# The order of set-up work and of the first two steps in a graph network with an FFN behind it

**Trace summary.** How to read it: one execution, slowest core, us unless ns; L and a number is a source line. 1 busy time by engine, 2 the same in 40 slices (tenths; PEclk the granted TensorE clock), 3 DMA queues, 4 the chain that set the end, 5 groups by cost and what they waited for, 6 DMA issues and landing times.

```text
span 485.9 us, 9933 instructions
## 1 busy us (share of the span) xinstructions
PE 444.4 (91%) x3484; PEld 326.7 (67%) x3484; DVE 398.2 (82%) x1113; ACT 305.2 (63%) x653; POOL 360.6 (74%) x379
## 2 busy tenths in 40 slices
PE   4889799999999999999999999999999999938863
PEld 3455476677777767686868686868686766826652
DVE  5777888989798888888888887878787766689995
ACT  2575656667675757585858575757585858437830
POOL 4567888878787878787878787878787865116884
PEclk9989999999999999999999999999999999988986
DMA  7964746856675957594749394748353313101995
GB/s 256 276 142 121 195 67 153 152 153 152 131 174 136 169 126 171 120 185 100 192 82 234 64 229 77 184 76 187 61 148 47 84 34 67 24 0 19 203 234 236
DMA packets 112848, 66.34 MB, mean 137 GB/s; under 512 B 103952, under 2 KB 104848, under 8 KB 110752
## 3 DMA queue, kind: packets, MB, share of 16 engines
q1 hardware_dynamic: 111472, 60.97, 53.7%
q0 software_dynamic: 1296, 4.72, 5.2%
q10 hardware_dynamic: 32, 0.03, 0.0%
HBM read 27.43 MB, written 13.11 MB: 83 GB/s over the span
## 4 chain that ended last, share of the span: by engine, by line
PE 73%; DVE 14%; issue 4%; POOL 4%; ACT 3%; DMA 1%; SPq 1%; DVEq 0%; POOLq 0%; ACTq 0%
PE banks L1093 11%; PE banks L1220 6%; PE banks L1221 5%; PE banks L1164 5%; PE banks L1147 5%; PE banks L1166 5%; PE banks L1165 5%; PE banks L1182 5%; PE banks L1183 5%; PE banks L1172 5%; PE banks L1174 5%; PE banks L1173 5%; PE banks L1148 5%; DVE r_parts L1054 3%; DVE H L1050 2%
## 5 line engine op out<-in xcount | busy, mean ns | idle before, releaser
L407 POOL TENSOR_TENSOR r_parts<-h,r_parts 128x512 f16<-128x512 f32 x64 | 75.6, 1182 | 26.2 <-ACT r_parts L525 24.5
L510 ACT ACTIVATE v<-x,rows 128x256 f32<-128x256 f32 x64 | 34.5, 588 | 67.4 <-POOL rows L399 67.4
L1164 PE MATMUL banks<-w_hi,rT_hi 128*128 128x256 f16 x256 | 69.8, 273 | 2.4 <-DVE x L847 1.2
L1165 PE MATMUL banks<-w_lo,rT_hi 128*128 128x256 f16 x256 | 69.8, 273 | 0.0
L1166 PE MATMUL banks<-w_hi,rT_lo 128*128 128x256 f16 x256 | 69.8, 273 | 0.0
L1093 PE MATMUL banks<-u_hi,H 128*128 128x257 f16 x256 | 58.8, 287 | 2.1 <-POOL u_lo L355 2.1
L403 POOL TENSOR_TENSOR rT_lo<-rT_hi,rT_lo 128x512 f16<-128x512 f32 x30 | 35.3, 1177 | 29.2 <-ACT rT_lo L515 29.1
L1093 PE MATMUL banks<-u_lo,H 128*128 128x256 f16 x256 | 57.0, 277 | 0.0
L1220 PE MATMUL banks<-m_hi,HT 128*128 128x256 f16 x240 | 53.4, 273 | 1.9 <-DVE m_lo L819 1.7
L1182 PE MATMUL banks<-rT_lo,H 128*128 128x256 f16 x240 | 53.3, 273 | 1.3 <-POOL rT_lo L403 1.2
L1221 PE MATMUL banks<-m_lo,HT 128*128 128x256 f16 x240 | 53.3, 273 | 0.0
(11 more groups left out here) (188 smaller groups left out, 1219.8 us busy)
## 6 DMA issues: line engine op xcount, KB each, us to landing
v<-in_adj_dram SPq DMA_DIRECT2D x16, 1024.0 KB, 6.5
x<-in_x_dram SPq DMA_DIRECT2D x16, 512.0 KB, 7.2
out_dram<-x SPq DMA_DIRECT2D x16, 512.0 KB, 7.9
out_dram<-x POOLq DMA_DIRECT2D x9, 512.0 KB, 6.6
v<-in_L_gnn_W_dram SPq DMA_DIRECT2D x2, 512.0 KB, 5.6
rT_hi<-r_parts SPq DMA_TRANSPOSE x64, 4.3
rT_lo<-r_parts SPq DMA_TRANSPOSE x64, 2.4
b_all<-in_L_gnn_b_dram SPq DMA_DIRECT2D x1, 256.0 KB, 7.6
```

Source lines behind the costliest of these rows:

```text
L407: nc.gpsimd.tensor_tensor(r_lo[:, t, :], h[:, t, :], r_hi[:, t, :], ALU.subtract).then_inc(r_lo_done, 1)
L1164: nc.tensor.matmul(dst, rT_hi[:, t, k, :], w2_hi[:, k, :], start=(k == 0), stop=False)
L1165: nc.tensor.matmul(dst, rT_hi[:, t, k, :], w2_lo[:, k, :], start=False, stop=False)
```

**Timings so far.**

- time, median of 3 runs: 485.46 us (484.02 to 485.62)
- the profiled execution's own time / its span: 488.07 us / 485.9 us
- TensorE busy: 444.4 us, 91%
- VectorE busy: 398.2 us, 82%
- GpSimd busy: 360.6 us, 74%
- ScalarE busy: 305.2 us, 63%
- TensorE busy from 10 to 22 us / 22 to 27 / 27 to 31: 10.28 of 12 us / 5.00 of 5 / 1.86 of 4
- from 31 to 38 us / 38 to 50 / 50 to 62: 7.00 of 7 us / 10.81 of 12 / 9.06 of 12
- from 62 to 90 us / 118 to 450: 27.74 of 28 us / 320.35 of 332
- TensorE clock granted from 31 to 38 us: 0.77 (1.00 from 38 to 118 us)

**Task.**

```python
def hypergraph_conv(x, adj, W, b):
    H = (adj != 0).astype(x.dtype)
    w = adj.reshape(N, -1)[:, :C]              # first row of adj: the edge weights
    xw = jnp.einsum('ncd,hd->nch', x, W)
    Dn = jnp.einsum('nce,ne->nc', H, w); Dn = jnp.where(Dn > 0, 1.0 / Dn, 0.0)
    Be = H.sum(axis=1);                  Be = jnp.where(Be > 0, 1.0 / Be, 0.0)
    m = Be[:, :, None] * jnp.einsum('nce,nch->neh', H, xw)
    return Dn[:, :, None] * jnp.einsum('nce,neh->nch', H, m) + b
...
def gnn(x):                                    # x is already normalised: u in the kernel
    h = jax.nn.relu(hypergraph_conv(x, adj, W1, b1))
    h = layer_norm(h, gamma, beta)
    return hypergraph_conv(h, adj, W2, b2) + x
...
x = x + gnn(_layernorm(x))
x = x + ffn_fp8(_layernorm(x), weight)         # one scale over all 16 graphs
```

**Patch.** Five things are reordered; no operation is added or removed. On GpSimd, the low half of the first u goes ahead of the edge weights' parts; the deviation of the second x goes between the products of W2 with gamma and with beta; the deviation of h of graph 0 goes ahead of the row scales of step 1; and the second half of base 0 goes from the end of step 0 into step 1, behind the two low halves of xw, without its wait for W2's split. On ScalarE, the high half of the second u goes ahead of the first half of W2's bias sum. On VectorE, W2's bias row is made ahead of its low half, and the first half of W1's and z's work changes places with the statistics of the second x.

```diff
--- before.py
+++ after.py
@@ -417,22 +417,23 @@
                 nc.gpsimd.tensor_copy(edge_w[:, :, :, 2], edge_rest2).then_inc(edge_w_done, 1)
 
             x_inverse_std(0)
+            u_low(0)
             edge_weight_parts()
-            u_low(0)
             pool.wait_ge(w2_in, 16)
             pool.wait_ge(gamma_in, 16)
             nc.gpsimd.tensor_tensor(w2g, w2_raw, gamma_row.unsqueeze(1).to_broadcast([PART, DT, F]), ALU.mult).then_inc(w2g_done, 1)
+            x_inverse_std(1)
             pool.wait_ge(beta_in, 16)
             nc.gpsimd.tensor_tensor(w2b, w2_raw, beta_row.unsqueeze(1).to_broadcast([PART, DT, F]), ALU.mult).then_inc(w2b_done, 1)
 
             def step(n):
                 if 1 < n < G:
                     make_base(n)
-                if n == 0:
-                    x_inverse_std(1)
+                if n == 1:
+                    h_inverse_std(0)
                 if live(n):
                     row_scale(n)
-                if live(n - 1):
+                if n > 1 and live(n - 1):
                     h_inverse_std(n - 1)
                 if live(n):
                     row_eps(n)
@@ -443,6 +444,8 @@
                 if 0 < n < G:
                     xw_low(n - 1, 0)
                     xw_low(n - 1, 1)
+                if n == 1:
+                    base_second_half(0)
                 if 0 < n < G:
                     r_low(n, 0)
                 if live(n + 1):
@@ -454,9 +457,6 @@
                         r_low(n, t)
                 if n == 0:
                     base_first_half(0)
-
-                    pool.wait_ge(w2_done, 1)
-                    base_second_half(0)
                 if n > 0 and live(n + 2):
                     x_inverse_std(n + 2)
 
@@ -583,8 +583,8 @@
                 sum_w2(0)
                 sum_w2(1)
                 centre_w2()
+                u_high(1)
                 bias_through_w2(0)
-                u_high(1)
                 relu(0, 0)
                 r_high(0, 0)
                 bias_through_w2(1)
@@ -891,11 +891,13 @@
                 link(nc.vector.reciprocal(w_inv[:, 1:2], w_pow2[:, 1:2]))
                 nc.vector.tensor_scalar(w_mul[:, 1:2], w_inv[:, 1:2], W_SCALE, None, ALU.mult).then_inc(scales_done, 1)
 
-            def apply_scale_of_w2():
+            def bias_of_xw():
                 link(nc.vector.tensor_scalar(bias_mul[:, :], w_inv[:, 1:2], X_SCALE, None, ALU.mult))
+                nc.vector.tensor_scalar(beta_w2[:, :], bias_bank, bias_mul[:, :], None, ALU.mult).then_inc(beta_w2_done, 1)
+
+            def degree_scale_of_w2():
                 link(nc.vector.tensor_scalar(dinv_mul[:, 1:2], w_pow2[:, 1:2], 1.0 / X_SCALE, None, ALU.mult))
                 nc.vector.tensor_scalar(dinv2[0][:, :], dinv_first[:, :], dinv_mul[:, 1:2], None, ALU.mult).then_inc(dinv2_done, 1)
-                nc.vector.tensor_scalar(beta_w2[:, :], bias_bank, bias_mul[:, :], None, ALU.mult).then_inc(beta_w2_done, 1)
 
             def finish_w2():
                 dve.wait_ge(w2_hi_done, 1)
@@ -937,12 +939,12 @@
                 m_low(0, 2)
                 m_low(0, 3)
                 finish_w1(0)
+                finish_w1(1)
                 x_stats(1, 1)
+                z_low(0, 0)
                 x_stats(1, 2)
-                z_low(0, 0)
                 x_stats(1, 3)
                 x_aggregate(1)
-                finish_w1(1)
                 z_low(0, 1)
                 degrees(0)
                 keep_binv(0)
@@ -971,8 +973,9 @@
                     m_low(n, 2)
                     m_low(n, 3)
                     if n == 1:
+                        bias_of_xw()
                         finish_w2()
-                        apply_scale_of_w2()
+                        degree_scale_of_w2()
                     degrees(n)
                     keep_binv(n)
                 if live(n - 2):
```

**Predicted.** TensorE hardly ever waits from about 62 us, so the change is worth what it moves that start: 1.2 and 2.1 us gained, about 3.0 us given back, -0.3 us, 485.1 us; range 482.6 to 487.4 us.

**Outcome.** Slower: a run takes 0.75% more time than it did.

| | before | changed |
|---|---|---|
| time, median | 485.54 us (484.02 to 487.01) | 488.94 us (487.62 to 489.99) |
| ratio to before | | 1.0075, 95% interval 1.0055 to 1.0095 |
| span of the profiled execution | 485.9 us | 486.2 us |

The change makes the kernel slower, by 0.75% in the ratio and 3.4 us in the medians, above the forecast range. Single executions of one order lie up to 5.8 us apart and differ in their mean granted clock, so the comparisons rest on many executions, and two single traces can differ by much less (here 0.3 us) than the medians.

What follows compares the result with a forecast made beforehand.

Steps and rivals of the forecast that it cites:

- W2's bias row ahead of its split takes away a 1.2 us wait: Set-up: the row's 0.5 us of work comes before an operation that waits for ScalarE anyway, so TensorE's 1.2 us wait goes.
- x's second deviation between W2's products gives almost nothing, because the second product holds VectorE: Set-up: GpSimd's second product starts just as u can and holds the second u up until about 25 us, as now.
- The first u_lo earlier releases nothing: Set-up: an earlier low half of the first u gains nothing, as TensorE's high products run past it.
- Base 0's second half comes out of one path and lands among the operations of u of graph 2: Second step: 2.35 us leaves GpSimd's path, edge sums come about 2 us earlier; u ends near where it did.
- The sum: TensorE gains 1.2 and 2.1 us ahead, gives back about 3.0 us at the wait for m_lo: -0.3 us.
- the reading that u ends about where it did: Second step: u of graph 2 starts about 2.1 us earlier but, among GpSimd's products, ends near its old time.
- the worst case: u of graph 2 ends 0.7 us later and the longer idle halves TensorE's clock for some 3 us: 487.5 us.
- the likeliest case: The wait behind u of graph 2 grows from 1.7 to 3 to 4 us, without half clock: 485.1 us.

**Why the prediction was wrong.**

**The main cause.** TensorE runs longer at half its clock. The reordered kernel gathers TensorE's waits of the second step into one wait of 3.8 us, and in both of its traces half clock follows. With the order left as changed and TensorE merely kept busy in that wait by 30 products whose results are thrown away, the time was 485.32 us, 0.9998 of the kernel before (0.9980 to 1.0016), where the changed kernel had measured 1.0075 (1.0055 to 1.0095) and, in a second measurement, 1.0032 (1.0010 to 1.0055). The single executions say the same: of 18 of the changed kernel, the five with a mean granted clock of 0.981 or 0.982 took 484.9 to 486.1 us, like the kernel before, and the thirteen at 0.970 to 0.978 took 487.3 to 490.0 us. A low mean need not cost time (the kernel before took 484.9 to 485.9 us at 0.976); the traces show where the half clock lies. From TensorE's first product through W1 to the third round of edge sums (the work after the outputs of step 1), the time was:

| trace | us | half clock in it |
|---|---|---|
| before | 62.41 - 21.95 = 40.46 | behind the wait for the second u_lo |
| before, a second trace | 60.04 - 21.42 = 38.62 | none |
| changed | 64.24 - 22.32 = 41.92 | behind both waits |
| changed, a second trace | 63.36 - 21.70 = 41.66 | behind both waits |
| changed, TensorE kept busy | 62.68 - 22.15 = 40.53 | behind the wait for the second u_lo |
| changed, but base 0's second half in its old place | 59.95 - 21.27 = 38.68 | none |

One stretch at half clock early costs 40.46 - 38.62 = 1.84 us (0.19 us of it is a shorter way to the second u_lo in the second trace), the one behind the long wait 41.92 - 40.53 = 1.39 us. At equal clock, early half clock in both, the changed order (kept busy) takes 40.53 us and the old one 40.46 us: no gain, no loss. Against the trace of before without half clock the changed kernel loses 41.92 - 38.62 = 3.3 us. That this is nearly the 3.4 us measured is partly luck, as the spans of these two traces differ by only 486.2 - 483.4 = 2.8 us: the changed one reached the stretch 0.9 us later, and its FFN took 1.4 us less.

**W2's bias row ahead of its split takes away a 1.2 us wait: right.** TensorE's first use of W2 no longer waits in the changed trace.

**x's second deviation between W2's products gives almost nothing, because the second product holds VectorE: right in the mechanism, a little too kind.** VectorE's small operation took 2.42 us and ended with GpSimd's 2.35 us product. What the forecast left out is that GpSimd's small row-scale operations moved too: they now run against u and the mask (one took 1.21 us instead of 0.20 us), so the second u_lo started at 28.75 us and TensorE's wait for it went from 2.14 to 2.43 us. With the set-up's old order it was 1.43 us in one trace, and the stretch of the table took 59.96 - 22.06 = 37.90 us. The Trainium skill, page "SBUF — State Buffer", section "SBUF: two separate sides", calls the pair of ports that VectorE and GpSimd share an exclusive lock: whichever starts first, a GpSimd operation or a VectorE operation in a two-port mode or with two inputs in SBUF, keeps it for the whole instruction, and the other fully blocks. The trace of the kernel before agrees: VectorE's small operation started 1.12 us into GpSimd's product (22.53 for 21.41 us) and ended with it (23.79 and 23.76 us). In the changed trace the two end together as well, but VectorE's is listed 0.03 us ahead of GpSimd's, so which was first isn't seen there.

**The first u_lo earlier releases nothing: right.** It started at 9.84 us instead of 11.09 us, and no wait of TensorE became shorter by it.

**Base 0's second half comes out of one path and lands among the operations of u of graph 2: right in the mechanism, with two terms of the sum too large.** The four operations of u took 5.09 us instead of 3.06 us, and the wait behind it was 3.78 us, forecast 3 to 4 us. With that product cut to one column in the same place, u took 3.06 us and the wait was 1.75 us. The sum took 3.3 us (1.2 and 2.1) as gained on TensorE ahead of that wait; counted from the first product through W1, the edge sums that waited came 1.94 us earlier (52.16 - 22.32 for 53.73 - 21.95 us). More than 2.3 us could not be had, as the two waits ahead were 1.2 us for the bias row and 1.1 us here, in the kernel before:

```profile
PE banks L1182 <- POOL rT_lo L403: 1.1, 1, 1.1
```

It took 3.0 us as given back, though a wait that grows from 1.7 to 3 to 4 us gives back 1.3 to 2.3 us; from those edge sums to the outputs it was 7.00 instead of 4.98 us, 2.0 us. That both terms were a us too large and cancel is luck. What holds the net near nothing is the reading that u ends about where it did: in both traces the outputs start 3.39 us after u's end.

**The step that failed is the price of the long wait.** The sum counted the 3 to 4 us of waiting as just its length, cancelled it against what had been gained, and came to -0.3 us. At equal clock the runs show +0.1 us. But half the clock behind the wait was kept for the worst case, though the profile before showed it behind a wait of only 2.1 us, and a wait of nearly twice that was part of the likeliest case; it measured 1.39 us (1.1 us in the second trace of the changed kernel). With it alone the time would be about 486.9 us (an estimate, 485.5 + 1.4), still within the range. The 488.9 us need the early stretch at half clock too, 1.8 us, and that wasn't priced either: the profile before had it, but was of an execution of 488.07 us, 2.6 us above the median, and the same kernel traced at 485.22 us had none. Half clock at both places belonged in the sum, and the range had to reach past 487.4 us for both to fit in. The Trainium skill, page "TensorE: Matmul & The Clock Gate", Part 1, says that the clock knows only two levels, 1.2 GHz when idle and 2.4 GHz when busy; the products 0.21 and 0.11 us apart agree.

**What stays open.** Why the early stretch at half clock comes in some executions and not in others isn't settled: it was there behind waits of 2.1 and 2.4 us in four traces, and not there behind waits of 1.4, 1.9, 2.3 and 2.4 us in four. So whether the changed set-up brings it more often, and how much of the loss is that, isn't shown: the trace with TensorE kept busy accounts for 1.4 us, while the median lay 3.6 and 2.0 us below the two of the changed kernel. A single wait of 3.34 us, with the old set-up, went without half clock in the one trace taken of it, the fastest of ten executions. With base 0's second half put back the ratio was 1.0007 (0.9988 to 1.0027), with the set-up put back 1.0016 (0.9996 to 1.0036): well under the changed kernel's first measurement, but their intervals overlap that of its second, so what either part is worth alone isn't settled. And without the long wait, too, single executions took 487.2 to 488.0 us (four of ten with base 0's second half put back, four of ten with it cut to one column); none of these has a trace.

**What to carry to other kernels.**

Where TensorE is the bound, two short waits can be cheaper than one long wait of the same sum: look at the granted clock behind the wait, not only at its length, and where a wait grows beyond the shortest one that was seen with half clock behind it (here 2.1 us), put that half clock into the sum, not only into the worst case. Before moving a GpSimd product, list VectorE's operations that will run beside it, and add most of its length to those that were seen to end with such products (here 2.0 us for a product of 2.4 us). When single executions differ by more than the effect, see whether the traced one lies near the median, and take a second trace of the kernel before ahead of explaining a difference of traces.

**What was not expected of the hardware.**

The same kernel, before, ran the same products from 29.6 or 30.3 us on at a granted clock of 1.00 in one trace and 0.81 (over 29 to 38 us) in another, after waits of 1.95 and 2.14 us; that alone moves the end by about 2 us. With thirty products whose results are thrown away in its long wait, a kernel that had measured 488.94 and 487.31 us took 485.32 us.
